# Ternary weights as tiny fp16 numbers, sums in halves, and a free row for the last tiles

**Trace summary.** How to read it: one execution, slowest core, us unless ns; L and a number is a source line. 1 busy time by engine, 2 the same in 40 slices (tenths; PEclk the granted TensorE clock), 3 DMA queues, 4 the chain that set the end, 5 groups by cost and what they waited for, 6 DMA issues and landing times.

```text
span 458.0 us, 6762 instructions
## 1 busy us (share of the span) xinstructions
PE 398.7 (87%) x1757; PEld 202.4 (44%) x1790; DVE 389.1 (85%) x593; ACT 392.0 (86%) x505; POOL 300.0 (66%) x434
## 2 busy tenths in 40 slices
PE   4769696986999999999998989999898988995786
PEld 3444443533554454445443545455443543442232
DVE  5497887996998997999978998999789999979681
ACT  1459998998999999999899989999999799999510
POOL 5144634587888678766786768687848387868730
PEclk9889896997999999999999999999999899998889
DMA  8999381414557583945575686848492627462444
GB/s 271 412 281 343 83 334 64 131 37 114 140 145 197 130 216 94 217 129 153 147 149 171 187 162 180 188 138 208 138 180 78 156 71 165 100 150 46 98 110 138
DMA packets 110325, 73.86 MB, mean 161 GB/s; under 512 B 86984, under 2 KB 86992, under 8 KB 109520
## 3 DMA queue, kind: packets, MB, share of 16 engines
q1 hardware_dynamic: 110288, 73.43, 60.3%
HBM read 44.05 MB, written 8.39 MB: 114 GB/s over the span
## 4 chain that ended last, share of the span: by engine, by line
PE 21%; DVE 15%; issue 15%; POOL 12%; ACT 6%; DMA 2%; DVEq 0%; POOLq 0%; SPq 0%; ACTq 0%
PE acc L631 9%; PE z L609 7%; DVE am L1972 4%; DVE hid L1967 3%; DVE hid L1958 3%; POOL hid L1546 2%; PE z L616 2%; POOL pk L1539 2%; DMA q2T<-hid 2%; ACT junk_v L1181 1%; POOL kap L1541 1%; ACT junk_l L1187 1%; DVE xs L1996 1%; POOL xc L1492 1%; ACT L1144 1%
## 5 line engine op out<-in xcount | busy, mean ns | idle before, releaser
L609 PE MATMUL z<-w1q,q1T 128*128 128x512 bf16 x497 | 122.7, 388 | 3.7 <-DMA q1T<-q 1.5
L631 PE MATMUL acc<-w2q,q2T 128*128 128x512 bf16 x500 | 120.2, 389 | 2.8 <-DMA q2T<-hid 2.1
L1967 DVE SCALAR_TENSOR_TENSOR hid<-hid,rstd,beta 128x2048 f32<-128x2048 f32 x32 | 78.4, 2458 | 1.8 <-POOL rstd L1534 1.8
L631 PEld LDWEIGHTS acc<-w2q,q2T 128*128 128x128 f16 x512 | 50.8, 100 | 64.5 <-issue 7.3
L1958 DVE SCALAR_TENSOR_TENSOR hid<-hid,nmu,gain 128x2048 f32<-128x2048 f32 x32 | 76.8, 2402 | 3.0 <-DMA gain<-in_g_dram 1.7
L609 PEld LDWEIGHTS z<-w1q,q1T 128*128 128x128 f16 x512 | 49.3, 100 | 60.8 <-issue 6.6
L1170 ACT ACTIVATE hid<-z,fac 128x1024 f32<-128x1024 f32 x64 | 69.8, 1112 | 5.4 <-PE z L616 5.1
L1546 POOL TENSOR_SCALAR hid<-hid,kq 128x2048 int16<-128x2048 f32 x32 | 72.8, 2277 | 0.7 <-DVE kq L1981 0.7
L1972 DVE TENSOR_REDUCE am<-hid 128x1 f32<-128x2048 f32 x32 | 72.7, 2271 | 0.0
L1187 ACT ACTIVATE junk_l<-hid 128x2048 bf16<-128x2048 f32 x32 | 60.9, 1902 | 9.4 <-DVE hid L1967 9.2
L1181 ACT ACTIVATE junk_v<-hid,gsum 128x2048 bf16<-128x2048 f32 x32 | 63.8, 1994 | 0.5
(11 more groups left out here) (111 smaller groups left out, 588.9 us busy)
## 6 DMA issues: line engine op xcount, KB each, us to landing
xT<-in_xT_dram SPq DMA_DIRECT2D x32, 256.0 KB, 3.8
ctxT<-in_ctxT_dram SPq DMA_DIRECT2D x32, 256.0 KB, 3.0
xs<-in_x_dram SPq DMA_DIRECT2D x32, 256.0 KB, 3.1
ctx<-in_ctx_dram SPq DMA_DIRECT2D x32, 256.0 KB, 3.1
out_dram<-xs SPq DMA_DIRECT2D x32, 256.0 KB, 2.5
hid<-in_w1T_dram SPq DMA_DIRECT2D x4, 1024.0 KB, 10.4
hid<-in_w2T_dram SPq DMA_DIRECT2D x4, 1024.0 KB, 9.1
gain<-in_g_dram SPq DMA_DIRECT2D x1, 1024.0 KB, 5.7
```

Of the source, the lines that this page charges most:

```text
L609: pe.matmul(z_ps[h][:, c * CH:(c + 1) * CH], q1T[:, t % 4, k, :], w1q[:, k, f0:f0 + CH], start=(k == 0), stop=False)
L631: mm = pe.matmul(a, q2T[:, t % 2, c, :], w2q[:, c, :], start=False, stop=(c == FC - 1))
L1967: dve.scalar_tensor_tensor(out=hh, in0=hh, scalar=rstd[:, t:t + 1], in1=beta[:, :], op0=ALU.mult, op1=ALU.add).then_inc(s_l, 1)
```

**Timings so far.**

| what | value |
|---|---|
| median of three runs | 457.0 us |
| the profiled execution's own time | 459.84 us |
| its span | 458.0 us |
| PE busy | 398.7 us (87%) |
| DVE busy | 389.1 us (85%) |
| ACT busy | 392.0 us (86%) |
| POOL busy | 300.0 us (66%) |
| DMA, mean | 161 GB/s |

**Computes.**

```python
x = x + xattn(_layernorm(x), ctx, mask)     # 32 tiles of 128 rows, D = 512
x = x + ffn(_layernorm(x), w1, b1, ln_g, ln_b, w2, b2)   # inner 2048

def xattn(h, m, mask):      # m: 128 x 512 per tile
    s = einsum('bsd,bmd->bsm', h, m) / sqrt(512); s = where(mask, s, -1e30)
    return softmax(s) @ m

def act_quant(x):
    scale = 127.0 / clip(max(abs(x), -1), 1e-05)
    return clip(round(x * scale), -128, 127) / scale

def weight_quant(w):
    scale = 1.0 / clip(mean(abs(w)), 1e-05)          # one scale for a whole matrix
    return clip(round(w * scale), -1, 1) / scale

def bitlinear158(x, w, b):
    return act_quant(rms_norm(x)) @ weight_quant(w).T + b

def ffn(x, w1, b1, ln_g, ln_b, w2, b2):
    h = gelu(silu(bitlinear158(x, w1, b1)))
    h = layer_norm(h, ln_g, ln_b)
    return bitlinear158(h, w2, b2)
```

**Change tried.** Weights become fp16 numbers of value -2^-24, 0 or 2^-24, the smallest steps of fp16, so that writing a scaled weight as fp16 rounds it. Activations are rounded in the same way, with no offset, and the column sums of the weights go away. The rounding runs on VectorE, ScalarE and GpSimd, followed by one clamp in place on VectorE. Every weight chunk's absolute sum is made in two halves, one on ScalarE and one on VectorE. The mean terms of the attention scores move from GpSimd to ScalarE, which writes them straight from PSUM, and the copies of the column sums of the context go away. The last two tiles write their gained row into a row of the ring that is free, and no longer wait for the variance pass. The factor columns are padded to 128 in a ring of eight, and small scales are made for one tile at a time. The orders of the calls on all five engines, and the order of the loads, are new as well; `...` marks what is left out.

```diff
-W1_STEPS = (2, 3, 2, 3)
-W2_STEPS = (2, 3, 2, 3)
+STEPS = 2
-        w1q = sb("w1q", [P, DC, FF], BF16)
-        w2q = sb("w2q", [P, FC, D], BF16)
+        w1q = sb("w1q", [P, DC, FF], F16)
+        w2q = sb("w2q", [P, FC, D], F16)
-        q1 = sb("q1", [P, 3, D], I16)
+        q1 = sb("q1", [P, 3, D], F16)
-        bcols = sb("bcols", [P, NS, 2, ROWS], BF16)
+        bcols = sb("bcols", [P, BR, P], BF16)
+        def row_of(t):
+            return (t + G) % HR if t >= NT - TAIL else t % HR      # TAIL = 2
...
 # TensorE
-            def fold_w1(q):
-                ...
-                for c in range(DC):
-                    mm = pe.matmul(acc[1][:, :], fold[:, :], w1q[:, c, q * CH:(q + 1) * CH], start=(c == 0), stop=(c == DC - 1))
-                mm.then_inc(s_folded, 1)
-            def fold_w2():
-                ...
-                for c in range(FC):
-                    mm = pe.matmul(acc[1][:, :], fold[:, :], w2q[:, c, :], start=(c == 0), stop=(c == FC - 1))
             def first_product(t, h):
...
-                if t == 0:
-                    pe.wait_ge(s_frow, 2 + 2 * h)
                 pe.wait_ge(s_brow, t + 1)
 # ScalarE
             def weight_sum(k, c):
-                act.activation(unread, raw[:, c, :], ACT.Abs, accum_out=wsum[:, k, c:c + 1]).then_inc(s_wsum[k], 1)
+                act.activation(unread, raw[:, c, half(0)], ACT.Abs, accum_out=wsum[:, k, c:c + 1]).then_inc(s_wsum[k], 1)
             def round_w1(q):
-                ww = w1raw[:, :, q * CH:(q + 1) * CH]
-                act.activation(ww, ww, ACT.Identity, bias=c_round[:, 0:1], scale=wscale[:, 0:1]).then_inc(s_w1q[q], 1)
+                cols = slice(q * CH, (q + 1) * CH)
+                act.activation(w1q[:, :, cols], w1raw[:, :, cols], ACT.Identity, scale=wscale[:, 0:1]).then_inc(s_w1q[q], 1)
-            def copy_fold_w1(q): ...
-            def copy_fold_w2(): ...
-            def copy_sums(t):
-                act.activation(csum[:, t // 2 % 2, :, :].rearrange("p a b -> p (a b)"), csum_ps, ACT.Copy).then_inc(s_csum, 1)
+            def mean_term(t):
+                act.wait_ge(s_csp, t // 2 + 1)
+                act.wait_ge(s_mv1, t + 1)
+                wait(act, s_centred, t - CR + 1)
+                act.activation(corr[:, t % CR, :], csum_ps[:, t % 2 * P:(t % 2 + 1) * P], ACT.Identity,
+                               scale=mv1[:, t, 0:1]).then_inc(s_corr, 1)
 # GpSimd
+            def round_w1(q):
+                pool.wait_ge(s_wsc[0], 1)
+                pool.tensor_scalar(w1q[:, :, cols], w1raw[:, :, cols], wscale[:, 0:1], 1.0, ALU.mult, ALU.mult).then_inc(s_w1q[q], 1)
+            def round_w2(c):
+                pool.tensor_scalar(w2_flat(c), w2raw[:, c, :], wscale[:, 1:2], 1.0, ALU.mult, ALU.mult).then_inc(s_w2q[c], 1)
-            def mean_term(t):
-                pool.tensor_scalar(corr[:, t % 4, :], csum[:, t // 2 % 2, t % 2, :], nm1[:, t:t + 1], 0.0, ...)
             def round_q2(t):
-                pool.tensor_scalar(q2_of(t), hid[:, t % HR, :], kq2[:, t:t + 1], BYTE_OFFSET, ALU.mult, ALU.add).then_inc(s_q2, 1)
+                pool.tensor_scalar(q2_of(t), hid[:, row_of(t), :], kq2[:, t:t + 1], HALF_STEP, ALU.mult, ALU.mult).then_inc(s_q2, 1)
 # VectorE
             def weight_sum(k, c):
-                dve.tensor_reduce(wsum[:, k, c:c + 1], raw[:, c, :], AX_X, ALU.add,
+                dve.tensor_reduce(wsum[:, k, 4 + c:5 + c], raw[:, c, half(1)], AX_X, ALU.add,
                                   apply_absolute_value=True).then_inc(s_wsum[k], 1)
-            def whole_w1(q): ...        # scale and max to int32, then min to bf16
+            def round_w1(q):
+                dve.tensor_scalar(w1q[:, :, cols], w1raw[:, :, cols], wscale[:, 0:1], None, ALU.mult).then_inc(s_w1q[q], 1)
             def clamp_w1(q):
-                dve.tensor_scalar(w1q[:, :, cols], w1raw[:, :, cols], ROUND, -1.0, ALU.subtract, ALU.max).then_inc(s_w1q[q], 1)
-                dve.wait_ge(s_w1q[q], 2)
-                dve.tensor_scalar(w1q[:, :, cols], w1q[:, :, cols], 1.0, None, ALU.min).then_inc(s_w1q[q], 1)
+                dve.tensor_scalar(w1q[:, :, cols], w1q[:, :, cols], HALF_STEP, -HALF_STEP, ALU.min, ALU.max).then_inc(s_w1q[q], 1)
             def gained(t):
-                dve.wait_ge(s_var, t + 1)
+                if t >= NT - TAIL:
+                    dve.wait_ge(s_gelu, t + 1)
+                    dve.wait_ge(s_q2T[(t - G) % 2], landed(t - G, 2))
+                else:
+                    dve.wait_ge(s_var, t + 1)
                 dve.wait_ge(s_nmu, t + 1)
-                dve.scalar_tensor_tensor(out=hh, in0=hh, scalar=nmu[:, t:t + 1], in1=gain[:, :],
+                dve.scalar_tensor_tensor(out=hid[:, row_of(t), :], in0=hid[:, t % HR, :], scalar=nmu[:, t:t + 1], in1=gain[:, :],
                                          op0=ALU.add, op1=ALU.mult).then_inc(s_u, 1)
 # orders, first part of ScalarE's: the calls on weights and the first tiles
+            weight_sum(0, 1) ... weight_sum(0, 3) ... weight_sum(0, 0) ... weight_sum(0, 2) ... round_w1(2)
-            weight_sum(0, 0) ... weight_sum(0, 2) ... round_w1(1) ... round_w1(3)
+            weight_sum(1, 1), weight_sum(1, 3), weight_sum(1, 0) ... weight_sum(1, 2), silu(0, 0)
-            weight_sum(1, 0) ... silu(0, 0) ... silu(0, 1), weight_sum(1, 2)
+            ... silu(0, 1), round_w2(1), round_w2(3), silu(1, 0)
-            ... silu(1, 0), silu(1, 1), gelu(0), round_w2(1) ... silu(2, 1), variance(1), round_w2(3)
 # GpSimd rounds w1 quarters 0 and 3 and w2 chunks 0 and 2, VectorE w1 quarter 1, ScalarE the other three
...
```

More of the change, by code:

```diff
@@ L51, in build @@
     XR = 12
+    CR = 6
+    TAIL = 2
+    BR = 8
     HR = 8
@@ L258, in load_beta @@
                 sp.dma_start(beta[:, :], b_in.to_broadcast((P, FF))).then_inc(s_beta, 16)
-            load_xT(0)
[L262 to L275, removed]
+            load_ctx(0)
+            load_ctxT(0)
+            load_x(0)
+            load_mask(0)
+            load_mask(1)
+            load_w1(0)
+            load_w1(1)
+            load_x(1)
+            load_b1()
+            load_b2()
+            load_ctxT(1)
+            load_ctxT(2)
+            load_xT(0)
             load_x(2)
@@ new lines, in _ @@
+            load_ctx(2)
+            load_xT(4)
+            load_ctx(3)
+            load_xT(5)
+            load_w2(1)
+            load_w2(2)
+            load_w2(3)
+            transpose_q1(0)
+            load_ctxT(6)
+            load_ctx(4)
+            load_ctxT(7)
+            load_xT(6)
+            transpose_q1(1)
+            load_x(6)
+            load_xT(7)
+            load_ctx(5)
+            load_x(7)
+            transpose_q1(2)
+            load_ctxT(8)
+            load_mask(2)
@@ L313, in _ @@
+            load_ctxT(9)
+            load_gain()
+            load_beta()
+            load_xT(8)
+            load_ctxT(10)
+            load_x(8)
+            load_x(9)
+            transpose_q1(3)
             load_ctx(6)
-            load_ctxT(10)
-            load_x(9)
-            load_xT(8)
+            load_mask(3)
+            load_xT(9)
             load_ctxT(11)
             load_ctx(7)
+            load_ctx(8)
+            load_xT(10)
             transpose_q1(4)
-            load_xT(9)
+            load_ctx(9)
@@ L335, in _ @@
+            transpose_q2(1)
+            load_xT(12)
+            transpose_q1(7)
+            load_ctxT(14)
+            load_ctx(11)
             store(0)
-            load_ctx(10)
             transpose_q2(2)
+            store(1)
+            load_x(12)
+            load_x(13)
+            load_xT(13)
+            load_ctxT(15)
+            transpose_q2(3)
+            load_ctx(12)
             transpose_q1(8)
-            load_ctx(11)
-            load_x(12)
-            store(1)
+            load_xT(14)
@@ L390, in _ @@
-            transpose_q2(8)
-            load_ctx(17)
-            load_ctx(18)
+            load_xT(16)
+            store(4)
+            load_ctxT(18)
+            load_ctx(15)
+            store(5)
+            load_x(16)
+            transpose_q2(6)
+            load_x(17)
+            transpose_q2(7)
+            load_xT(17)
+            load_ctxT(19)
+            load_ctx(16)
+            transpose_q1(12)
+            load_xT(18)
+            transpose_q1(13)
+            store(6)
+            load_ctx(17)
@@ L393, in _ @@
+            store(7)
+            load_x(18)
+            load_x(19)
+            load_xT(19)
+            load_ctxT(20)
+            transpose_q1(14)
+            transpose_q2(8)
+            transpose_q1(15)
+            load_ctxT(21)
+            load_ctx(18)
+            load_mask(5)
             transpose_q2(9)
             store(8)
-            transpose_q1(16)
+            load_xT(20)
+            load_ctxT(22)
+            load_mask(6)
             load_ctx(19)
+            store(9)
             load_x(20)
-            transpose_q1(17)
@@ L417, in _ @@
[L417 to L420, removed]
+            load_ctx(20)
```

(285 more changed lines are left out.)

1879 lines of the change are left out of this document (759 added, 1120 removed).

**After the run.** Change in run time: -2.8%.

The changed kernel takes 445.06 us (median of four runs, 442.38 to 448.06) against 456.93 us beside it; the ratio is 0.9723, 95% interval 0.9672 to 0.9774. It lies inside the predicted range and 4 us under the predicted time. Medians are of all runs and ratios of the fast ones alone, so a ratio can differ a little from the quotient of two medians.

The account below looks back on a forecast made before the run. The start was taken as bound by a chain from first weights to first Silu, the rest by ScalarE once full; 457 - 4 - 3 - 1.5 is about 448.5, taken as 449 us, range 440 to 458.

Parts of the forecast that it names:

- The chain to the first Silu gets 4 us shorter: At the start: column-sum products and row copies removed, weight sums halved; the first Silu comes some 4 us earlier.
- VectorE's 11 us less show as 3 us in the stretch behind: After the first Silu, where ScalarE waits: VectorE's 11 us less work shows as some 3 us.
- The free row gives 1.5 us in the drain: In the drain: last gains start before the variance pass, bringing back 1.5 us of VectorE's 3.63 us idle.
- Steady state: no change; ScalarE's own load gives almost nothing: In the middle: no change; ScalarE's load falls about 1 us in all, which gives almost nothing.
- The other side: At the start: ScalarE's four second-matrix sums await late transfers, all engines start late, end near 462 us; slower: 0.15.

**Why the prediction was right in direction and size, and wrong in where the time comes from.**

The forecast was 449 us, range 440 to 458; measured were 445.06. The sum behind it had three terms, and none of them gave at the end what it said. That they add up to within 4 us of the measured time is luck.

- *The chain to the first Silu gets 4 us shorter.* Wrong in sign for the kernel as it is. The first Silu starts at 55.7 us where it started at 44.0. The reason given was that column-sum products, row copies and half of each last sum go away. With the new functions in the orders of calls of the kernel before, and the mean terms left on GpSimd, their going did bring the first Silu to 40.1 us, 3.9 us earlier, though profiles of kernels with one and the same start differ by up to 2.4 us there. The step that failed is that the sum took nothing for what the new orders do to the start. They put the half sum of the first weight chunk and the work on the biases ahead of VectorE's first statistics, so that the first exponential starts at 21.7 us where it started at 12.4, and they run six tiles of attention ahead of the first Silu instead of four. ScalarE is idle for 10.3 us more in the first 50 us.
- *VectorE's 11 us less show as 3 us in the stretch behind.* The saving was 9.2 us (389.1 to 379.9 us busy): the eight clamps took 8.0 us and not the 5.5 that 0.69 us each would make, since two of them took some 2 us. Its worth was not shown. With the new functions in the old orders, and only the mean terms left as before, the kernel took 455.2 us, ratio 0.9986 with an interval that holds 1. Work taken off VectorE, TensorE and ScalarE in the start changed nothing at the end that can be measured.
- *The free row gives 1.5 us in the drain.* Wrong. Without it the kernel took 445.75 us. The last gain starts at 421.5 us, after the variance pass that it was freed from, which ended at 419.97 us: until then VectorE had the tile before in its list, and the mean that the gain reads came from GpSimd at 421.4 us. The drain is shorter all the same, 33.2 us from the last Silu to the end where it was 38.0, but by the new orders: it is 33.0 us without the free row and 37.2 us with the free row in the old orders.
- *Steady state: no change; ScalarE's own load gives almost nothing.* This is the step that hid the gain, put at nothing where the stretch from tile 8 to tile 24 gets 7.1 us shorter. ScalarE's pace was named as what sets the middle, rightly: five table loads added by a tiny exponential each made the changed kernel 6.1 us slower. But its load was counted from passes only, and the list of passes comes to 2 us less and not the 1 us stated (2.8 us were measured beside the loads). The new orders need six table loads for four tiles where the old ones needed seven, 48 for 54 in all, 1283 ns each. From tile 8 to tile 24 ScalarE's busy time falls from 186.4 to 182.0 us and its idle time from 6.9 to 4.2 us, so the stretch goes from 193.3 to 186.2 us.
- *The other side: sums of the second matrix ahead of the first Silu make everything start late and end near 462 us.* The first Silu did come 11.7 us late, but not by late transfers: the last four of these sums run back to back from 50.1 to 54.4 us without a wait. And the conclusion did not come true: the start's lateness is not the end's, since attention work was done in the meantime and ScalarE's idle time after 50 us is 11 us less.

The Trainium skill, in "ScalarE: Activation LUTs", section "What ACT_TABLE_LOAD costs", gives 1283 ns for a load and about 2.66 us in all with a drain for every switch. The 1283 ns are this trace's. The drain is not: the load at 42.67 us follows a pass that began at 42.06 us and took 0.59, the pass behind it starts at 43.96 us, and five loads more cost 6.1 us at the end, 1.2 us each (four of them 5.0 us in the stretch from tile 8 to tile 24). The measurement decides. The Trainium skill's rule to batch activation calls by table set (the same page, section "Table sets: the hidden batching unit") fits what the new orders do, with 48 loads for 54.

The main cause, outright: it is two parts of the change together, the new orders of calls and the mean terms that ScalarE writes straight from PSUM. All four corners were measured, each with the new rounding and the free row; "orders" takes in the order of the loads and GpSimd's share of the weight rounding, which the old orders do without:

| | mean terms on GpSimd, as before | mean terms on ScalarE |
|---|---|---|
| old orders | 455.2 us (0.9986) | 493.5 us (1.0797) |
| new orders | 453.2 us (0.9921) | 445.1 us (0.9723) |

The orders alone give 2 us (3 by the ratios). The mean terms on ScalarE give 8 us in the new orders (9 by the ratios, which are the fairer measure, as the two kernels were not timed in the same session) and cost 38 us in the old ones, where they stand ahead of the means that they read: ScalarE idled for 41.8 us in front of them. Put back on GpSimd in the new orders, they lengthen GpSimd's list (313.8 us busy for 296.5), centring waits 8.5 us instead of 3.3 for another small factor of GpSimd, and ScalarE's exponentials wait 13.7 us for centring instead of 6.7. That these waits carry the 8 us is read from the profiles and was not tried by itself.

Why the orders alone give so little, the profiles show stretch by stretch (us, one profiled execution each, by the Silus' first halves; the two in the middle have the new functions, and the mean terms on GpSimd):

| stretch | before | old orders | new orders | changed kernel |
|---|---|---|---|---|
| start to the first Silu | 44.0 | 40.1 | 52.9 | 55.7 |
| first Silu to tile 8 | 98.2 | 97.3 | 96.3 | 93.2 |
| tile 8 to tile 24 | 193.3 | 195.5 | 191.5 | 186.2 |
| tile 24 to the last Silu | 84.5 | 82.3 | 78.7 | 77.3 |
| last Silu to the end | 38.0 | 37.2 | 32.6 | 33.2 |

The new orders take 13 us off everything behind the first Silu and put 13 us ahead of it. The mean terms on ScalarE then take off another 9 us behind it.

What stays open: in the run with the new orders and the product on GpSimd, the places of the 32 products were set by hand from the changed kernel's times, so a better order for it may exist, and 8 or 9 us is the most that is shown for the move. The new orders were tried as a whole: the saved table loads, the shorter drain and GpSimd's share of the rounding were not taken apart, nor was it tried whether the old functions with six table loads for four tiles would gain on their own. And no run has the new orders with the early start of the old ones, so what the later start still costs at the end is open.

**What to carry to other kernels.**

Where an engine is over 95% busy in the middle, count everything in its line, the table loads too; here a load added in that stretch cost nearly its full length at the end. A reordering that saves loads is worth what its whole list is worth: here six loads fewer came with a later start, and the orders alone gave 2 us. A pass moved to another engine carries its inputs' lateness with it: on engines that run their calls in a fixed order the move and the order have to be judged together, since the same move was worth -8 us or +38 us. And work removed from the start is not yet time at the end: here it brought the first Silu 3.9 us forward, and the end by no more than the runs' own spread.

**What the runs showed of the hardware that was not expected.**

Small passes on GpSimd have no fixed length. The source views of one small product (128x2, twice 128x1), before and after, give least, median and greatest ns:

```profile
L1539 POOL TENSOR_SCALAR pk<-ysum x17: 192/1417/2280, 93.3 to 440.2; 128x2 f32<-128x2 f32 x15, 128x1 f32<-128x1 f32 x2
```

```profile
L1469 POOL TENSOR_SCALAR pk<-ysum x17: 192/193/2105, 105.6 to 433.0; 128x2 f32<-128x2 f32 x15, 128x1 f32<-128x1 f32 x2
```

The pass takes 0.19 us or up to twelve times that. In the drain the rows show what ran beside such a pass: the last tile's `rstd`, a 128x1 power, took 0.55 us beside a VectorE reduction in the kernel before (first two lines), and 2.54 us beside the last gain in the changed one:

```profile
428.22 2.27 DVE L1972 TENSOR_REDUCE am<-hid 128x1 f32<-128x2048 f32 x1
429.15 0.55 POOL L1534 TENSOR_TENSOR rstd<-ve,c_neghalf 128x1 f32<-128x1 f32 x1
...
421.50 2.35 DVE L1845 SCALAR_TENSOR_TENSOR hid<-hid,nmu,gain 128x2048 f32<-128x2048 f32 x1 [0.18 <-POOL nmu L1456]
421.72 2.54 POOL L1464 TENSOR_TENSOR rstd<-ve,c_neghalf 128x1 f32<-128x1 f32 x1
```

It goes the other way as well, as two gains of the kernel before show, the second of which starts 0.46 us after a rounding pass of GpSimd has begun:

```profile
418.36 2.34 DVE L1958 SCALAR_TENSOR_TENSOR hid<-hid,nmu,gain 128x2048 f32<-128x2048 f32 x1
...
430.98 1.97 POOL L1546 TENSOR_SCALAR hid<-hid,kq 128x2048 int16<-128x2048 f32 x1 [0.36 <-DVE kq L1981]
...
431.44 3.65 DVE L1958 SCALAR_TENSOR_TENSOR hid<-hid,nmu,gain 128x2048 f32<-128x2048 f32 x1
```

And numbers of the smallest size that fp16 has cost nothing extra to write: a weight rounding pass of 128x2048 takes 1972 ns on GpSimd, where the pass that writes int16 activations takes 1.97 us, and 2000 ns on ScalarE, where the old one that writes f32 took 2.10 us.
